# A fused attention and spiking feed-forward block: the next batch's token load moves ahead of an output store and of two stack loads

**Trace summary.** One profiled execution on the slowest core, in us unless ns is written; L12 is line 12 of the kernel. 1 busy time (PEld: TensorE's weight loads), 2 busy tenths in 40 slices (PEclk: granted clock), 3 DMA queues, 4 the chain that ended last, 5 costly groups with the idle time before them and its releaser, 6 DMA issues.

```text
span 2602.6 us, 68279 instructions
## 1 busy us (share of the span) xinstructions
PE 2403.2 (92%) x25560; PEld 1013.7 (39%) x25560; DVE 1453.1 (56%) x2444; ACT 1996.3 (77%) x2123; POOL 859.0 (33%) x801
## 2 busy tenths in 40 slices
PE   5999989989899898999989899898998989989996
PEld 2343434434344343444434344343443434434343
DVE  6446555555565565555665455655556555555564
ACT  3887878878688687887868778687887868868786
POOL 5324333233332333323343133432324333233420
PEclk8999999999999999999999999999999999999999
DMA  4113031120312203131131311303113031130300
GB/s 138 26 39 78 18 99 34 53 72 19 93 32 64 69 19 91 26 89 45 30 79 26 100 34 33 81 21 100 34 44 74 18 100 34 55 64 21 111 18 26
DMA packets 128467, 143.40 MB, mean 55 GB/s; under 512 B 81937, under 2 KB 84242, under 8 KB 125714
## 3 DMA queue, kind: packets, MB, share of 16 engines
q1 hardware_dynamic: 127858, 138.61, 20.1%
q10 hardware_dynamic: 288, 0.39, 0.1%
HBM read 89.11 MB, written 34.08 MB: 47 GB/s over the span
## 4 chain that ended last, share of the span: by engine, by line
PE 68%; SPq 12%; DMA 10%; DVE 6%; issue 3%; POOL 0%; ACT 0%; DVEq 0%; POOLq 0%; ACTq 0%
PE acc L722 29%; PE scores L749 15%; PE aux L631 10%; PE aux L615 9%; SPq L505 8%; DMA x_tok<-x 5%; PE aux L637 4%; DMA q_scratch<-q_lo 3%; PE aux L623 2%; SPq L512 2%; DMA out<-x_out 1%; DVE r L1035 1%; DVE h_t L1041 1%; SPq L486 1%; SPq L492 1%
## 5 line engine op out<-in xcount | busy, mean ns | idle before, releaser
L928 ACT ACTIVATE e<-scores 128x1024 f32<-128x1024 f32 x2048 | 1954.1, 1025 | 555.8 <-PE scores L749 551.1
L722 PE MATMUL acc<-e,v_ones 128*32 128x512 f32 (+1 forms) x10240 | 1031.7, 521 | 4.6 <-issue 4.2
L749 PE MATMUL scores<-query_stack,key_stack 49*128 49x512 f16 x4096 | 732.0, 383 | 10.3 <-ACT e L928 6.1
L615 PE MATMUL aux<-xn_t,w_fc 64*128 64x512 f16 x3024 | 487.4, 387 | 137.4 <-DVE h_t L1041 126.9
L1319 POOL TENSOR_TENSOR r_squared<-r 128x512 f32<-128x512 f32 x256 | 275.4, 1076 | 848.5 <-DVE r L1035 823.1
L631 PE MATMUL aux<-w_proj,h_t 64*128 64x256 f16 x6144 | 506.6, 269 | 3.1 <-POOL h_t L1322 0.3
L722 PEld LDWEIGHTS acc<-e,v_ones 128*32 128x32 f32 x10240 | 270.0, 110 | 485.1 <-issue 397.0
L631 PEld LDWEIGHTS aux<-w_proj,h_t 64*128 64x128 f16 x6144 | 355.4, 94 | 103.9 <-PE aux L631 11.6
L749 PEld LDWEIGHTS scores<-query_stack,key_stack 49*128 49x128 f16 x4096 | 177.0, 94 | 523.6 <-ACT e L928 402.1
L1322 POOL TENSOR_TENSOR h_t<-r_squared,h_t 128x512 f16<-128x512 f32 x256 | 317.6, 1241 | 36.7
L615 PEld LDWEIGHTS aux<-xn_t,w_fc 64*128 64x128 f16 x3024 | 172.7, 95 | 347.4 <-DVE h_t L1041 148.5
(11 more groups left out here) (78 smaller groups left out, 1017.7 us busy)
## 6 DMA issues: line engine op xcount, KB each, us to landing
key_stack<-q_scratch SPq DMA_DIRECT2D x381, 64.0 KB
query_stack<-q_scratch SPq DMA_DIRECT2D x381, 64.0 KB
x_tok<-x SPq DMA_DIRECT2D x16, 1024.0 KB, 9.1
x_out<-x SPq DMA_DIRECT2D x32, 512.0 KB, 3.8
out<-x_out SPq DMA_DIRECT2D x31, 512.0 KB, 2.7
q_scratch<-q_hi SPq DMA_DIRECT2D x32, 256.0 KB
q_scratch<-q_lo SPq DMA_DIRECT2D x32, 256.0 KB
query_stack<-c_scratch SPq DMA_DIRECT2D x128, 4.0 KB
```

What stands on the lines that cost most here:

```text
L615: return nc.tensor.matmul(bank[:, :], w_fc16[here, x, part, f * P:(f + 1) * P], xn_t16[parity][here, y, part, half * HALF:(half + 1) * HAL ...
L722: ins = nc.tensor.matmul(acc[STRIP * n:STRIP * (n + 1), cols], v_ones[:, j, G * g + n, :], e[:, tile, n % 2, cols], start=j == 0 and low = ...
L749: return nc.tensor.matmul(bank, key_stack[base:base + 49, at, j * P:(j + 1) * P], query_stack[base:base + 49, at, half * HALF:(half + 1) * ...
L928: nc.scalar.activation(e[:, tile % NE, :, :], scores[tile % 2][:, :, :], ACT.Exp, scale=4.0 if exact else SCORE_SCALE).then_inc(s.exp_done, 1)
```

**Timings so far.**

| what | before |
|---|---|
| median of 3 runs | 2611.68 us (2601.18 to 2617.61) |
| profiled execution, its time and its span | 2604.5 us, 2602.6 us |
| TensorE matmul, busy | 2403.2 us, 92% |
| ScalarE, busy | 1996.3 us, 77% |
| VectorE, busy | 1453.1 us, 56% |
| GpSimd, busy | 859.0 us, 33% |
| chain that ended last, three largest engines | PE 68%, SPq 12%, DMA 10% |
| mean granted clock of TensorE | 0.97 |

**Computes.**

```python
# x: 16 batches x 1024 tokens x 256
xn = layernorm(x)
# attention: 16 heads of 16; queries, keys and values are all the same projection q
q = einsum('bnhd,hed->bnhe', xn.reshape(B, N, 16, 16), Wq)
attn = softmax(einsum('bnhe,bmhe->bhnm', q, q) * 4.0)     # scores / NORM, NORM = 16 ** -0.5
s = einsum('bhnm,bmhe->bnhe', attn, q).reshape(B, N, 256) @ Wp.T + bp
# feed-forward, then a spiking neuron over 5 steps
y = square(relu(xn @ W_fc.T)) @ W_proj.T                  # 256 -> 1024 -> 256
mem = 0
for step in range(5):
    reset = (mem - 1 > 0)
    mem = 0.9 * mem + y - reset * 1
    spk[step] = (mem - 1 > 0)
g = silu(sum(spk) / 5)
out = x + s * g
```

**Modification.** SyncE's order changes. The store of the first half of batch b-1's output and the reload behind it move from the end of one batch's list into the next one's, behind the load of batch b+1's tokens; the stack of head group 2 moves behind them as well, so that it is issued beside that of group 3. In `laid_out`, in all batches but the first and the last, the borders before and after turns 1 and 21 move down by two units of columns: turns 0 and 20 get two less, turns 2 and 22 two more. On VectorE the last three spike counts of quarter 1 move from position 33.3 to 34.6, its gate from 36.7 to 37.4 and its join from 36.8 to 37.5; ScalarE's tanh for it moves from turn 35 to 36.

```diff
+SHORTER = (1, 21)
@@ laid_out
     cuts = [even(begins[-1] * sum(share[:i]) / sum(share)) for i in range(slots + 1)]
+    if not first and not last:
+        for slot in SHORTER:
+            cuts[slot] -= 2
+            cuts[slot + 1] -= 2
@@ SyncE, body(b, parity, first, last)
                     if exact:
                         if not first:
+                            load_stack(b, NG - 2)
                             load_stack(b, NG - 1)
                         place_max(b)
                     if not last and not first:
                         load_x(b + 1)
+                    if not first:
+                        store_out(b - 1, 0)
+                        load_again(b - 1, 1)
                     if not exact and not first:
+                        load_stack(b, NG - 2)
                         load_stack(b, NG - 1)
...
                     store_q(b + 1)
-                    for g in range(NG - 1):
+                    for g in range(NG - 2):
                         load_stack(b + 1, g)
-                    store_out(b, 0)
-                    load_again(b, 1)
@@ ScalarE
-                    tasks = [(0, 26), (1, 35)]
+                    tasks = [(0, 26), (1, 36)]
@@ VectorE
-                        (32.3, spikes, (b, 1, (0, 1))), (33.3, spikes, (b, 1, (2, 3, 4))), (36.7, gate, (b, 1)))]
+                        (32.3, spikes, (b, 1, (0, 1))), (34.6, spikes, (b, 1, (2, 3, 4))), (37.4, gate, (b, 1)))]
...
-                    joins = [with_bias(30.2, 0, 0), with_bias(36.8, 0, 1)]
+                    joins = [with_bias(30.2, 0, 0), with_bias(37.5, 0, 1)]
```

**After the run.** The edit saved 6.1% of the run time.

The changed kernel takes 2449.43 us (median of four runs, 2448.45 to 2456.57); the kernel before, run beside it, 2612.19 us. The ratio is 0.9388, with a 95% interval of 0.9353 to 0.9423: 163 us less. The prediction was 2470 us with a range of 2445 to 2525.

A forecast was written before the change was run, and what follows sets the result against it. TensorE was taken to bound the kernel nearly everywhere, except a hole at each batch border. Terms of 8.5 plus 2 less 0.5 us made 10 us, times 14 gives 140 us: about 2472, predicted 2470 us, range 2445 to 2525.

The forecast's parts named there:

- this mechanism and its place: At each batch border the late token load holds VectorE 9.35 us at the statistics; the late relu leaves TensorE without feed-forward pieces.
- two stacks less issued ahead of the load: SyncE's order at the batch border: load issued about 10 us earlier, right after the buffer is free, two stacks behind it.
- about when VectorE asks: Token load at the batch border: with a flight like the present one, lands at about 1322.5 to 1323.5 us.
- 0.5 us a border for sharing the flight with the store: Token load at each of 14 batches: about 0.5 us taken off the gain because load and store share their flight.
- 2 us a border for matmuls at a lowered clock after the stall: TensorE after each border's wait: about 2 us gained, because it runs 4.3 us at a granted clock of 0.55.
- 8.5 us of wait: TensorE's wait for h_t at the batch border: about 8.5 us gained for each of 14 batches.
- The step that failed: Border moves in the layout and later spike counts on VectorE: put at zero gain.
- The row of waits that the forecast rested on: TensorE's waits for h_t: nearly all of 126.9 us, longest 9.9 us, put down to the batch borders.
- The way to the other side: Load queues with store and reload, group 2's late stack holds unit 2's scores: about 2650 us; slower by over 1%: 0.01.

**Why the prediction was right, and which term it missed.**

**The cause.** In the kernel before, the next batch's tokens landed 9.3 us on average after VectorE asked for them, at 14 batch borders; VectorE's wait row shows it (total us, times, longest):

```profile
DVE stats L959 <- DMA x_tok<-x: 130.4, 14, 11.2
```

VectorE works in a fixed order, so the evacuations behind the statistics came late and TensorE ran out of matmuls. The change lands the load 4 to 5 us ahead of need. With SyncE's new order alone the kernel took 2463.2 us against 2608.1 for the kernel before, and the 14 long waits of TensorE, 111.9 us in all, were gone. With the other moves alone it took 2599.7 us and kept them. The forecast named this mechanism and its place, and both held. One detail was misread, in the title too: the forecast has two stacks less issued ahead of the load, but only the stack of head group 2 moved, since that of group 3 stood behind the load already; the load was still issued 10.5 us sooner.

**What counts is the landing.** Counted from the start of the last copy out of the token buffer, VectorE asks for the tokens at 11.9 to 12.2 us, at every one of the 14 borders of every run. The moments in the table are of one border of each profile; the waits are those of all borders in the profiled execution (2467 and 2486 us in the two rows in the middle), and the last column is the median of all executions.

| ahead of the load | issued | landed, or wait ended | VectorE waits for the tokens | TensorE waits for h_t | time |
|---|---|---|---|---|---|
| neither (whole change) | +0.8 us | +6.8 us | 0 us | 1.4 us | 2449 us |
| store and reload | +3.5 us | +13.5 us | 24.2 us | 16.2 us | 2473 us |
| stack of group 2 | +8.3 us | +14.5 us | 34.9 us | 26.1 us | 2480 us |
| both (the other moves alone) | +11.6 us | +22.2 us | 134.1 us | 124.7 us | 2600 us |

Either half of the move alone gets most of the gain: 24 or 31 us are lost with one of them put back, and 150 with both. (These were timed in another group of runs than the whole change; by the ratios to the kernel before they are 26, 29 and 150 us.) The slack of 5 us is spent once, and what goes past it reaches TensorE nearly whole: waits of VectorE of 9.35, 2.52 and 1.53 us, in the kernel before, with the stack put back and with the store and reload put back, stood ahead of waits of TensorE of 7.98, 1.67 and 0.68 us. The forecast put the load at landing "about when VectorE asks", because it used the old flight of about 10 us, and it took off 0.5 us a border for sharing the flight with the store. The load flew 6.0 us with the store right behind it and no wait was left, so the runs show no such loss.

**The clock.** The forecast took 2 us a border for matmuls at a lowered clock after the stall. The new order alone took 28.9 us off TensorE's busy time, 2.06 a border, for the same 25560 matmuls. In the kernel before, TensorE stood 7.98 us at the border shown, until 1335.63 us. The stretch around the end of that stall there (first fence), and two stretches of the run with the stack put back ahead of the load, around the end of a stall of 1.67 us and of one of 3.76 us (second fence); the third number from the right is the granted clock:

```profile
1332.00:1341.30 9.30, 5.67 (x28) 1.30 (x30) 6.95 (x21) 1.03 (x1) 5.35 (x6) 0.52 0.15 34
```

```profile
1272.80:1277.00 4.20, 3.09 (x28) 0.88 (x30) 3.99 (x8) 1.80 (x2) 3.41 (x4) 1.00 0.71 192
817.00:825.00 8.00, 7.44 (x39) 1.82 (x40) 6.50 (x21) 2.07 (x3) 6.28 (x6) 0.58 0.66 158
```

The clock was 0.52, the level of 1.2 GHz for nearly all of the stretch, after the stall of 7.98 us, and 1.00, or 2.4 GHz, again from 1341.3 us on; after the stall of 1.67 us it stayed at 1.00, and after that of 3.76 us it was 0.58. In the run with the stack put back, seven of the 13 stalls at borders, those of 1.98 to 3.76 us, had such a stretch behind them, and the six of 0.47 to 1.67 us had none. So the stretch after the stalls of the kernel before cost about a quarter as much again as the 8.0 us of a stall, and with the stack put back the 37.9 us that its profiled span is longer than that of the whole change come from 24.7 us more of waiting and 14.7 us more of busy time, 39.4 together. The Trainium skill, "TensorE: Matmul & The Clock Gate", section "What's actually happening", says that the throttled clock is the default and that activity lifts it; the trace agrees, 0.52 behind the 7.98 us of idle time and 1.00 where matmuls had run again.

**The sum.** The forecast was 8.5 us of wait, 2 us of clock and 0.5 us off, 10 us for each of 14 borders, 140 us. The waits were 8.0 us and nothing was to be taken off, so that the two errors of 0.5 us cancelled: the new order alone shortened the profiled span by 140.0 us and the median by 144.9. That the sum came out so close is luck in this part; the mechanism and the size of its two terms were not.

**The step that failed.** "The border moves and the later spike counts I put at zero." The later counts were worth nothing that was measured, but the moved borders of turns 1 and 21 were worth 13.1 us: 2449.4 us with the new order and the borders, 2462.5 us with the new order and the counts, on the same chip. The row of waits that the forecast rested on, 126.9 us in 44 waits, had room for it: only 14 could belong to the borders between batches, and they measure 111.9 us. The other 30 come to 15 us. 28 of them, 0.49 us each and 13.7 us in all, stood in turns 1 and 21 of 14 batches, where two matmuls that open a new feed-forward group waited for VectorE to empty the memory that they write; moving the turn's borders by one pair put them behind the next turn's scores and sums. The forecast took 8.5 us for each of 14 borders, 119 us, counted part of the short waits in with the long ones and gave the moved borders nothing. The 13.1 us are most of what the forecast of 142 us less was short of the 163 measured; the rest, about 8 us, lies within the spread of the kernel before (2601 to 2618 us).

**The way to the other side** was, in the forecast, that the load would be no sooner and the late stack would hold up scores. The load was issued 10.5 us sooner, and TensorE's scores waited for a stack once in the whole run, 3.9 us, as before (once, 3.6 us).

**What stays open.** With the border and count moves alone, 8 us came of the 13 that the borders gave on top of the new order; the two intervals are too wide to call that a difference. The profiles say more: with these moves alone the short waits were gone, but the 14 long waits came to 123.3 us instead of 111.9, which takes back 11.4 of the 13.7 us, and the profiled execution (2605.6 us) was no faster than that of the kernel before (2604.5). A wait ahead of a longer one, whose end the load sets, seems to be worth little until the longer one is gone; with one profile of each this is likely, not shown.

**What to carry to other kernels.**

Where an engine stands at a load, follow the issuing queue back to when the buffer came free: all that is issued or waited for between the two delays the load, whatever its own urgency. Then compare the landing with the moment at which the consumer asks: a load that lands before it leaves nothing more to gain there, and what comes after it reached TensorE nearly whole here, with a lowered clock on top behind the longer stalls. And split a row of waits by its count before dividing it by the number of borders: 14 waits of 8 us and 30 of 0.5 us had two causes here, and two fixes.

**What the runs showed of the hardware.**

The same 1 MB load flew a median of 5.8 to 6.0 us where the store was issued right behind it and SyncE then waited for that store's end (the whole change, the new order alone or with one of the other moves, the stack of group 2 put back ahead). It flew 9.1 to 9.5 us where the reload of 512 KB was issued just ahead of it and stacks followed at once (the kernel before, the other moves alone, the store and reload put back ahead). Which of the two, the reload or the stacks, takes the 3.5 us was not separated.

The issue of one stack, 14 transfers of 64 KB or less, kept SyncE's queue from 1312.57 to 1319.26 us at the border shown of the kernel before: 6.7 us, longer than the load's flight after, 6.0 us. The Trainium skill, "DMA: Bandwidth & Descriptors", section "Issuing engines are not separate DMA queues", says that the sequencer's time to initiate a transfer "is usually small relative to the DMA itself"; no row here has the flight of one of these small transfers, so for a single one that is not tested. What the trace shows is that 14 issues of about 0.5 us in a row add up to more than the flight of the large load that stood behind them.
